# Residual product of an attention layer as four quadrant matmuls in two PSUM banks, with the last layer's output kept by field

## The chip, the core and the metric

The kernel runs on one core of a Trainium2 chip. The metric is the time of one execution on the device in microseconds (us), median of several; lower is better. The engines are TensorE (PE, with PEld for its weight loads), VectorE (DVE), ScalarE (ACT), GpSimd (POOL) and SyncE (SP, which here only issues DMAs). Each runs its own stream of instructions in order and waits for the others by semaphores. Everything is computed in fp32, and the trace shows each fp32 matmul as two passes over the same columns.

## The reference

A recommender with self-attention over 26 embedded fields of width 64, for 16384 examples:

```python
emb = emb_tables[jnp.arange(26), sparse_idx]            # (B, 26, 64)
att = emb
for l in range(3):                                      # H = 2 heads of 32
    q, k, v = (split_heads(att @ w[l]) for w in (Wq, Wk, Wv))
    out = softmax(q @ k.T) @ v                          # per example and head, 26 x 26
    att = relu(merge_heads(out) + att @ Wres[l])
h = relu(relu(concat(dense, emb) @ W1 + b1) @ W2 + b2)  # 1677 -> 256 -> 128
y = sigmoid(relu(X @ lin_W + lin_b) + concat(att, h) @ out_W)
```

## The kernel before

**Layout.** An iteration (a "turn") takes 256 examples as 128 pairs; there are 64 turns. An example of a pair has its 64 features on partitions 0 to 63, the other on partitions 64 to 127 (`halves`). The pairs are cut into 8 chunks of 16; a chunk has 16 x 26 = 416 columns. A unit is one chunk in one layer, so a turn has 24 units and the program 1536. `x0` holds the embeddings, `x` the output of layers 1 and 2, `x_end` that of layer 3, as [pair, field].

**Slots.** The order of work is written out: in slot s every engine does one stage of several units (`PROJ, SCORE, PROB, SPREAD, VALUE = 5, 4, 3, 2, 1`). PE's slot holds, in this order:

- the projections q and k of unit s+5 (L341, L343): four 64x64 matmuls of 416 columns, one in each quadrant of the array, into the banks `q_ps` and `k_ps`. They wait for the copies of the previous unit's keys (`qk_ready` from ACT, `k_rest_ready` from DVE);
- the values v of unit s+1 (L354): four matmuls of 128 columns with `x` as the weights;
- the residual of unit s (L364): one matmul of 416 columns whose weights are `Wres` twice on the diagonal of a 128x128 matrix, into the bank `o_ps`. It waits for `x_ready`, that is, until ACT has read unit s-1 out of `o_ps`;
- from slot 10 to 23 two products of the dense net's first layer (L383, L386); in slots 9, 11, ... 23 four transposes of gathered embeddings (L317); in slot 0 the dense net's second layer (L398), in slot 2 the product of `x_end` with the output weights (L407), in slot 3 the last products (L414 to L418);
- the scores of unit s+4 (L433) and, added onto the residual in `o_ps`, probabilities times values of unit s (L445): 16 matmuls of 104 columns each.

ACT's slot: q out of PSUM (L470), three of four key blocks (L473), exp (L478), v out of PSUM (L484), relu of `o_ps` into `x` or `x_end` (L504), and in some slots L512 and L519 (dense net), then the transposed embeddings into `x0` (L526), which stand last. DVE's slot: the fourth key block (L572), row maximum (L575), the 32x32 transposes of the probabilities (L579), subtraction (L582), row sum, reciprocal and normalization (L587 to L592), and in slots 3 and 4 the sigmoid's steps (L601 to L608). POOL gathers the embeddings (L293) and then copies `x0` into the layout of the dense net, `x_dnn` (L274), one chunk at a time, 32 copies a turn.

The eight PSUM banks are `q_ps, k_ps, v_ps, s_ps, o_ps, t_ps, d_ps, f_ps`. `d_ps` holds the dense net's first layer, `f_ps` its second and the outputs.

Of the kernel before, what the change touches and what calls it, by code (L numbers as in the profile page):

```python
# [25 lines left out]

CYCLE = PE_ROWS * FIELDS // 256
# [14 lines left out]
L2_SLOT, ATT_SLOT, FINAL_SLOT, SIGMOID_SLOT = 0, 2, 3, 4  # L42


def interacting_attention_recommender(nc, table, idx, offs, xt, wq, wk, wv, wr, w1, b1, w2, b2,
# [9 lines left out]
    with ctx:  # L55
# [6 lines left out]
        def sem(name):  # L62
# [3 lines left out]
        w_att = sb("w_att", [PE_ROWS, LAYERS, 2, PE_ROWS])  # L66
        w_qk = sb("w_qk", [PE_ROWS, LAYERS, PE_ROWS])
# [10 lines left out]
        pick = sb("pick", [PE_ROWS, 2])  # L78
# [8 lines left out]
        x_end = sb("x_end", [PE_ROWS, PAIRS, FIELDS])  # L87
# [23 lines left out]
        q_ps, k_ps, v_ps, s_ps, o_ps, t_ps, d_ps, f_ps = (  # L111
            bank(n) for n in ("q_ps", "k_ps", "v_ps", "s_ps", "o_ps", "t_ps", "d_ps", "f_ps"))
# [77 lines left out]

        def moved(it, s):
# [10 lines left out]
        def _(sp):  # L202
# [50 lines left out]
        def _(pool):  # L253
            pool.memset(w_att[:, :, :, :], 0.0).then_inc(w_zeroed, 1)
# [9 lines left out]
            def twins_of(it):  # L264
# [3 lines left out]
                for c in range(CHUNKS):  # L268
                    wait(pool, x0_ready, it * CHUNKS + (c + 1))
                    pool.sem_inc(cleared, 1)  # L270
                    for e in range(2):
                        twins = x0[halves[e], c, :, 0:FIELDS].rearrange("p n (i t) -> p t i n", t=2)
# [37 lines left out]
        def _(pe):  # L310
# [15 lines left out]
            def slot(it, s):  # L326
# [3 lines left out]
                if there:  # L330
# [316 lines left out]
```

## Time and profile before

| | |
|---|---|
| median of 3 runs | 8073.05 us (8073.0 to 8074.56) |
| the profiled execution | 8071.57 us |
| its span, first to last instruction | 8069.8 us |
| granted TensorE clock | 0.994 of full speed |
| busy: PE / PEld / DVE / ACT / POOL | 98% / 68% / 70% / 72% / 54% |
| PE's instructions | 135808 matmul passes |

The profile comes from one execution. A row of the timeline gives the start and the duration of an instruction or of a row of equal ones; matmul passes overlap in it, so the time that a piece of PE's work takes is read from its start to the start of the next piece, not from its duration.

### The profile page before, as it was taken

Reading aid. Unit: us, or ns where it says so; the run is one execution under the profiler, and the core shown is the slowest. Engines: PE = TensorE matmul, PEld = TensorE weight load, DVE = VectorE, ACT = ScalarE, POOL = GpSimd, SP = SyncE. Lnnn points to the kernel's source line nnn. Section 1 sums busy time; section 2 is a strip of 40 time slices with the busy share of each in tenths; the row PEclk is TensorE's granted clock in tenths of the full one; section 3 lists DMA queues with packets and bytes.
Section 4 is the critical chain, followed back from the end, with each engine's and each line's share of the span. In section 5 each row is a group of like instructions: output and inputs, shape, how many; then the busy total and the mean of one; then the engine's idle time right before and its main releaser. Section 6 shows DMA issues by size and latency. Waiting matters only on the chain.

```text
span 8069.8 us, 338688 instructions
## 1 busy us (share of the span) xinstructions
PE 7925.1 (98%) x135808; PEld 5495.3 (68%) x135808; DVE 5682.0 (70%) x10961; ACT 5808.6 (72%) x11649; POOL 4368.9 (54%) x5449
## 2 busy tenths in 40 slices
PE   7999999999999999999999999999999999999999
PEld 4666666666666666666666666666666666666666
DVE  5677677776777676767777677767676777767776
ACT  5677777777777677777777777767777777777776
POOL 7555555555555555555555555555555555555550
PEclk9999999999999999999999999999999999999999
DMA  3222222222222222222222222222222222222222
GB/s 76 64 69 68 65 69 66 68 68 64 70 67 68 66 67 69 67 65 68 68 67 69 64 69 67 67 65 68 68 68 65 68 67 67 69 64 70 67 67 52
DMA packets 411303, 540.48 MB, mean 67 GB/s; under 512 B 155241, under 2 KB 159798, under 8 KB 409654
## 3 DMA queue, kind: packets, MB, share of 16 engines
q1 hardware_dynamic: 303286, 409.64, 18.6%
q0 software_dynamic: 106496, 109.26, 7.7%
q8 instruction: 1112, 18.22, 1.0%
q14 instruction: 409, 3.35, 0.1%
HBM read 115.58 MB, written 0.07 MB: 14 GB/s over the span
## 4 chain that ended last, share of the span: by engine, by line
PE 97%; issue 1%; POOL 1%; DMA 0%; ACT 0%; DVE 0%; POOLq 0%; SPq 0%; DVEq 0%
PE v_ps L354 21%; PE s_ps L433 16%; PE q_ps L341 16%; PE o_ps L445 14%; PE o_ps L364 13%; PE d_ps L383 9%; PE t_ps L317 3%; PE f_ps L407 3%; POOL rows L293 1%; PE d_ps L386 1%; PE f_ps L398 1%; PE k_ps L343 1%; PE f_ps L418 0%; PE f_ps L416 0%; PE f_ps L414 0%
## 5 line engine op out<-in xcount | busy, mean ns | idle before, releaser
L293 POOL DMA_INDIRECT rows<-in_table,idx_now x3328 | 3167.0, 952 | 2945.6 <-PE t_ps L317 2029.7
L575 DVE TENSOR_REDUCE row_max<-s_ps 128x16 f32<-128x416 f32 x1536 | 908.0, 591 | 2158.4 <-PE s_ps L433 2114.7
L473 ACT ACTIVATE k_bd<-k_ps 32x416 f32<-32x416 f32 x4608 | 2341.8, 508 | 53.7
L354 PEld LDWEIGHTS v_ps<-w_att,x 128*128 128x128 f32 x12288 | 1493.9, 192 | 1014.8 <-issue 1014.8
L354 PE MATMUL v_ps<-w_att,x 128*128 128x128 f32 x12288 | 1789.6, 289 | 8.1 <-issue 8.1
L274 POOL COPY x_dnn<-x 64x208 f32<-64x208 f32 x2048 | 1182.3, 577 | 606.0 <-POOL x_dnn L274 397.1
L341 PE MATMUL q_ps<-x,w_qk 64*64 64x416 f32 x6144 | 1426.2, 537 | 58.6 <-issue 58.4
L433 PE MATMUL s_ps<-k_bd,q_sb 128*32 128x104 f32 x49152 | 1446.7, 256 | 0.0
L433 PEld LDWEIGHTS s_ps<-k_bd,q_sb 128*32 128x32 f32 x49152 | 1089.4, 109 | 516.1 <-issue 495.6
L343 PE MATMUL k_ps<-x,w_qk 64*64 64x416 f32 x6144 | 1426.6, 537 | 0.0
L445 PE MATMUL o_ps<-pt_bd,v_sb 128*32 128x104 f32 x49152 | 1398.0, 252 | 0.0
L364 PE MATMUL o_ps<-x,w_att 128*128 128x416 f32 x3072 | 1333.7, 516 | 0.6 <-ACT x_end L504 0.6
L445 PEld LDWEIGHTS o_ps<-pt_bd,v_sb 128*32 128x32 f32 x49152 | 1168.7, 109 | 7.2 <-issue 4.1
L504 ACT ACTIVATE x<-o_ps 128x416 f32<-128x416 f32 x1024 | 531.5, 519 | 866.3 <-PE o_ps L445 848.8
L579 DVE STREAM_TRANSPOSE pt_sb<-p_sb 128x512 f32<-128x512 f32 x1536 | 1076.7, 701 | 1.6 <-DMA pt_bd<-pt_sb 1.5
L470 ACT ACTIVATE q_sb<-q_ps 128x416 f32<-128x416 f32 x1536 | 795.9, 518 | 383.1 <-PE k_ps L343 382.2
L592 DVE TENSOR_TENSOR p_sb<-e_sb,row_inv 128x416 f32<-128x416 f32 x1536 | 932.7, 607 | 54.3 <-DVE row_inv L589 1.6
L572 DVE COPY k_bd<-k_ps 32x416 f32<-32x416 f32 x1536 | 901.0, 587 | 96.1 <-PE k_ps L343 48.9
L484 ACT ACTIVATE v_sb<-v_ps 128x512 f32<-128x512 f32 x1536 | 888.7, 579 | 6.8 <-PE v_ps L354 6.8
L383 PE MATMUL d_ps<-x_dnn,w_emb 128*128 128x256 f32 x3328 | 864.9, 379 | 15.0 <-POOL x_dnn L274 15.0
L478 ACT ACTIVATE e_sb<-e_sb 128x416 f32<-128x416 f32 x1536 | 846.1, 551 | 38.6 <-DVE e_sb L582 1.0
L587 DVE TENSOR_REDUCE row_sum<-e_sb 128x16 f32<-128x416 f32 x1536 | 868.3, 565 | 0.0
(50 smaller groups left out, 5109.6 us busy)
## 6 DMA issues: line engine op xcount, KB each, us to landing
pt_bd<-pt_sb SPq DMA_DIRECT2D x6144, 64.0 KB
rows<-in_table,idx_now POOLq DMA_INDIRECT x3328
x_all<-in_xt SPq DMA_DIRECT2D x64, 39.0 KB
idx_all<-in_idx SPq DMA_DIRECT2D x1, 1664.0 KB, 7.6
w_emb<-in_w SPq DMA_DIRECT2D x2, 832.0 KB
out<-result SPq DMA_DIRECT2D x64, 1.0 KB
w_sb<-in_w SPq DMA_DIRECT2D x1, 128.0 KB
w_qk<-in_wq SPq DMA_DIRECT2D x2, 48.0 KB, 6.3
```

What stands on the lines that cost most here:

```text
L274: pool.tensor_copy(x_dnn[halves[t], :, e, c, :], twins[:, t, :, :]).then_inc(x_dnn_ready, 1)
L293: pool.indirect_dma_start(out=rows[:, g, halves[e]], out_offset=None, in_=table, in_offset=bass.IndirectOffsetOnAxis(ap=idx_now[:, at:at + ...
L341: pe.matmul(q_ps[halves[e], 0:COLS], w_qk[halves[e], l, 0:EMB], src[halves[e], :, 0:FIELDS], start=True, stop=True)
L343: last = pe.matmul(k_ps[halves[e], 0:COLS], w_qk[halves[1 - e], l, EMB:], src[halves[1 - e], :, 0:FIELDS], start=True, stop=True)
L354: last = pe.matmul(v_ps[:, g * PE_ROWS:(g + 1) * PE_ROWS], src[:, 4 * g:4 * g + 4, :], w_att[:, l, 0, :], start=True, stop=True)
L364: pe.matmul(o_ps[:, 0:COLS], w_att[:, l, 1, :], source(l, c)[:, :, 0:FIELDS], start=True, stop=False, skip_group_check=True)
L383: last = pe.matmul(to, w1_emb[:, t, hidden], x_dnn[:, t, :, :, :].rearrange("p e c n -> p (e c n)"), start=t == 0, stop=False)
L433: last = pe.matmul(s_ps[FP * a:FP * a + FP, g * QCOLS:(g + 1) * QCOLS], q_sb[u % 2][:, p * FIELDS:p * FIELDS + FP], k_bd[u % 2][:, :, p * ...
L445: last = pe.matmul(o_ps[FP * b:FP * b + FP, g * QCOLS:(g + 1) * QCOLS], v_sb[u % VSLOTS][:, g, HD * b:HD * b + HD], pt_bd[u % BDSLOTS][:, ...
L473: last = act.activation(to, keys, ACT.Copy)
L579: dve.transpose(pt_sb[u2 % 2][:, :, :], p_sb[:, :, :]).then_inc(pt_done, 1)
L592: dve.tensor_tensor(p_sb[:, :, 0:FIELDS], e[:, :, :], row_inv[:, :].unsqueeze(2).to_broadcast(wide), ALU.mult).then_inc(p_ready, 1)
```

## The change

**Residual.** `Wres` is no longer laid on a diagonal. It stands with `Wq` and `Wk` as 64x64 blocks (`w_qkr`), and the residual is four 64x64 matmuls of 208 columns, one in each quadrant: r = 0 takes the chunk's first 8 pairs, r = 1 the last 8. `o_ps` has two banks, one for each r. With r = 1 each half of the array reads the other half's rows, so those pairs' two examples trade places at each layer; the product of probabilities and values takes its blocks accordingly (`of = b ^ (HEADS * r)`), and `pick` puts the places right at the end, with two matmuls instead of one. The four matmuls stand right behind the projections, ahead of the values, and with them the wait for `x_ready`.

**Banks.** `f_ps` is gone; its contents are in `d_ps`. The dense net's second layer moves from slot 0 to slot 1, and the first product of the dense net (slot 10) waits for `logit_ready`.

**Last layer.** `x_end` is [field, pair] instead of [pair, field]: ACT writes its elements 512 bytes apart, and L407 of before reads 128 elements in a row instead of 104 bytes apart.

**ACT.** The transposed embeddings are copied ahead of the relu, not last in the slot.

**POOL.** `x_dnn` is filled with 16 copies of two chunks instead of 32 of one.

```diff
-                u, n, there = unit(it, s)
-                if there:
-                    l, c = divmod(u, CHUNKS)
-                    wait(pe, x_ready, n)
-                    pe.matmul(o_ps[:, 0:COLS], w_att[:, l, 1, :], source(l, c)[:, :, 0:FIELDS], start=True, stop=False,
-                              skip_group_check=True)
+                u, n, there = unit(it, s)
+                if there:
+                    l, c = divmod(u, CHUNKS)
+                    wait(pe, x_ready, n)
+                    pe.sem_inc(pe_cleared, 1)
+                    for r in range(2):
+                        for e in range(2):
+                            rows_of = halves[e ^ r]
+                            pe.matmul(o_ps[halves[e], r, 0:SIDE], w_qkr[rows_of, l, 2, :], side(source(l, c)[rows_of, :, :], r),
+                                      start=True, stop=False, skip_group_check=True)
...
-L2_SLOT, ATT_SLOT, FINAL_SLOT, SIGMOID_SLOT = 0, 2, 3, 4
+L2_SLOT, ATT_SLOT, FINAL_SLOT, SIGMOID_SLOT = 1, 2, 3, 4
...
-                        last = pe.matmul(f_ps[FP * j:FP * j + FP, EXAMPLES:EXAMPLES + PAIRS], ow_att_sb[:, f, :], x_end[:, :, f],
+                        last = pe.matmul(d_ps[FP * j:FP * j + FP, EXAMPLES:EXAMPLES + PAIRS], ow_att_sb[:, f, :], x_end[:, f, :],
...
-                            last = pe.matmul(o_ps[FP * b:FP * b + FP, g * QCOLS:(g + 1) * QCOLS],
-                                             v_sb[u % VSLOTS][:, g, HD * b:HD * b + HD],
-                                             pt_bd[u % BDSLOTS][:, :, g * BLOCKS + b, 0:FIELDS], start=False, stop=True,
+                            r, q = divmod(g, QUADS // 2)
+                            of = b ^ (HEADS * r)
+                            last = pe.matmul(o_ps[FP * b:FP * b + FP, r, q * QCOLS:(q + 1) * QCOLS],
+                                             v_sb[u % VSLOTS][:, g, HD * of:HD * of + HD],
+                                             pt_bd[u % BDSLOTS][:, :, g * BLOCKS + of, 0:FIELDS], start=False, stop=True,
...
-                        to = x_end[:, c * CHUNK:(c + 1) * CHUNK, :]
-                    act.activation(to, o_ps[:, 0:COLS].rearrange("p (n f) -> p n f", f=FIELDS), ACT.Relu).then_inc(x_ready, 1)
+                        to = x_end[:, :, c * CHUNK:(c + 1) * CHUNK].rearrange("p f n -> p n f")
+                    act.activation(to.rearrange("p (r n) f -> p r n f", r=2),
+                                   o_ps[:, :, 0:SIDE].rearrange("p r (n f) -> p r n f", f=FIELDS), ACT.Relu).then_inc(x_ready, 1)
...
-                for c in range(CHUNKS):
-                    wait(pool, x0_ready, it * CHUNKS + (c + 1))
+                for c in range(0, CHUNKS, 2):
+                    wait(pool, x0_ready, it * CHUNKS + (c + 2))
...
-                            pool.tensor_copy(x_dnn[halves[t], :, e, c, :], twins[:, t, :, :]).then_inc(x_dnn_ready, 1)
-                            pool.wait_ge(x_dnn_ready, it * CHUNKS * 4 + (4 * c + 2 * e + t + 1))
+                            pool.tensor_copy(x_dnn[halves[t], :, e, c:c + 2, :].rearrange("p i c n -> p i (c n)"),
+                                             twins[:, t, :, :]).then_inc(x_dnn_ready, 1)
+                            pool.wait_ge(x_dnn_ready, it * CHUNKS * 2 + (2 * c + 2 * e + t + 1))
```

PE's order in one plain slot (no dense product, no transposes), first before, then after the change. Lines of the changed kernel are its own: L347 and L349 are the projections, L362 the residual, L372 the values, L446 the scores, L460 probabilities times values.

```order
L341 MATMUL q_ps<-x,w_qk 64x416
L343 MATMUL k_ps<-x,w_qk 64x416
L341 MATMUL q_ps<-x,w_qk 64x416
L343 MATMUL k_ps<-x,w_qk 64x416
L354 MATMUL v_ps<-w_att,x 128x128 x4
L364 MATMUL o_ps<-x,w_att 128x416
L433 MATMUL s_ps<-k_bd,q_sb 32x104 x16
L445 MATMUL o_ps<-pt_bd,v_sb 32x104 x16
```

```order
L347 MATMUL q_ps<-x,w_qkr 64x416
L349 MATMUL k_ps<-x,w_qkr 64x416
L347 MATMUL q_ps<-x,w_qkr 64x416
L349 MATMUL k_ps<-x,w_qkr 64x416
L362 MATMUL o_ps<-x,w_qkr 64x208 x4
L372 MATMUL v_ps<-w_v,x 128x128 x4
L446 MATMUL s_ps<-k_bd,q_sb 32x104 x16
L460 MATMUL o_ps<-pt_bd,v_sb 32x104 x16
```

The residual has moved ahead of the values, next to the other products that use the array in quadrants; the four groups around it keep their order.

ACT's order in a slot with transposes, before and after. L526 with `t_ps` and L504 with `o_ps` of before are L514 and L526 of the changed kernel.

```order
L470 ACTIVATE q_sb<-q_ps 128x416
L473 ACTIVATE k_bd<-k_ps 32x416 x3
L478 ACTIVATE e_sb<-e_sb 128x416
L484 ACTIVATE v_sb<-v_ps 128x512
L504 ACTIVATE x<-o_ps 128x16x26
```

```order
L485 ACTIVATE q_sb<-q_ps 128x416
L488 ACTIVATE k_bd<-k_ps 32x416 x3
L493 ACTIVATE e_sb<-e_sb 128x416
L499 ACTIVATE v_sb<-v_ps 128x512
...
L514 ACTIVATE x<-t_ps 128x16x26
L526 ACTIVATE x<-o_ps 128x16x26
```

In the rows of before the copy of `t_ps` (L526) follows as the next instruction behind L504; now it stands ahead of the relu.

## Rows read from the trace of the kernel before

**Rows 1.** The page, parts 1 and 4: busy time; last chain by engine.

```profile
PE 7925.1 (98%) x135808; PEld 5495.3 (68%) x135808; DVE 5682.0 (70%) x10961; ACT 5808.6 (72%) x11649; POOL 4368.9 (54%) x5449
...
PE 97%; issue 1%; POOL 1%; DMA 0%; ACT 0%; DVE 0%; POOLq 0%; SPq 0%; DVEq 0%
```

**Rows 2.** Timeline, PE, slot 4: start us, duration us, engine, line, operation.

```profile
4101.93 0.56 PE L341 MATMUL q_ps<-x,w_qk 64*64 64x416 f32 x1
...
4101.95 0.56 PE L343 MATMUL k_ps<-x,w_qk 64*64 64x416 f32 x1
4102.33 0.51 PE L341 MATMUL q_ps<-x,w_qk 64*64 64x416 f32 x1
...
4102.79 1.16 PE L354 MATMUL v_ps<-w_att,x 128*128 128x128 f32 x8
...
4104.58 0.92 PE L433 MATMUL s_ps<-k_bd,q_sb 128*32 128x104 f32 x32
4105.32 0.90 PE L445 MATMUL o_ps<-pt_bd,v_sb 128*32 128x104 f32 x32
4106.14 0.56 PE L341 MATMUL q_ps<-x,w_qk 64*64 64x416 f32 x1
```

**Rows 3.** Timeline, PE, the residual in slot 0 and what follows it.

```profile
4081.00 0.86 PE L364 MATMUL o_ps<-x,w_att 128*128 128x416 f32 x2
4081.70 1.03 PE L398 MATMUL f_ps<-h,w_sb 128*128 128x256 f32 x4
```

**Rows 4.** Timeline, ACT, slot 4; in brackets idle before and its releaser.

```profile
4102.07 0.52 ACT L504 ACTIVATE x<-o_ps 128x416 f32<-128x416 f32 x1 [1.24 <-PE o_ps L445]
4102.93 0.52 ACT L470 ACTIVATE q_sb<-q_ps 128x416 f32<-128x416 f32 x1 [0.34 <-PE k_ps L343]
...
4105.48 0.58 ACT L484 ACTIVATE v_sb<-v_ps 128x512 f32<-128x512 f32 x1
4106.28 0.52 ACT L504 ACTIVATE x<-o_ps 128x416 f32<-128x416 f32 x1 [0.22 <-PE o_ps L445]
```

**Rows 5.** Timeline, PE, slot 2: the product of x_end, first and last rows.

```profile
4091.25 3.59 PE L407 MATMUL f_ps<-x_end,ow_att_sb 128*32 128x128 f32 x50
...
4094.61 0.47 PE L407 MATMUL f_ps<-x_end,ow_att_sb 128*32 128x128 f32 x2
```

**Rows 6.** Timeline, DVE, slots 3 to 6.

```profile
4101.35 0.59 DVE L575 TENSOR_REDUCE row_max<-s_ps 128x16 f32<-128x416 f32 x1 [1.41 <-PE s_ps L433]
...
4105.57 0.59 DVE L575 TENSOR_REDUCE row_max<-s_ps 128x16 f32<-128x416 f32 x1 [0.17 <-PE s_ps L433]
...
4110.14 0.59 DVE L572 COPY k_bd<-k_ps 32x416 f32<-32x416 f32 x1
4110.75 0.59 DVE L575 TENSOR_REDUCE row_max<-s_ps 128x16 f32<-128x416 f32 x1
...
4114.59 0.59 DVE L575 TENSOR_REDUCE row_max<-s_ps 128x16 f32<-128x416 f32 x1
```

**Rows 7.** Timeline, PE, the first projection of slot 6.

```profile
4110.82 0.53 PE L341 MATMUL q_ps<-x,w_qk 64*64 64x416 f32 x1 [0.40 <-issue]
```

**Rows 8.** One line (L592, DVE): durations min/median/max in ns, over the run.

```profile
L592 DVE TENSOR_TENSOR p_sb<-e_sb,row_inv x1536: 592/592/975, 66.5 to 8047.2; 128x416 f32<-128x416 f32 x192
```

**Rows 9.** Timeline, POOL: two of the copies into x_dnn, slot 4.

```profile
4105.18 0.57 POOL L274 COPY x_dnn<-x 64x208 f32<-64x208 f32 x1 [0.16 <-POOL x_dnn L274]
4105.91 0.55 POOL L274 COPY x_dnn<-x 64x208 f32<-64x208 f32 x1 [0.17 <-POOL x_dnn L274]
```

**Rows 10.** Timeline, first PE in slot 0, then ACT in the same slot.

```profile
4079.14 0.56 PE L341 MATMUL q_ps<-x,w_qk 64*64 64x416 f32 x1
...
4080.41 0.53 ACT L526 ACTIVATE x<-t_ps 128x416 f32<-128x416 f32 x1
```

**Rows 11.** Groups by line: busy us, mean ns of one, idle before.

```profile
L557 DVE COPY pick<-ident 32x2 f32<-32x2 f32 x4 | 0.9, 218 | 0.1
L559 DVE COPY ow_att_sb<-ow_in 64x26 f32<-64x26 f32 x2 | 0.4, 190 | 0.1
```

More of the change, by code:

```diff
@@ L77, in interacting_attention_recommender @@
         lb_sb = sb("lb_sb", [2, 1])
-        pick = sb("pick", [PE_ROWS, 2])
+        pick = sb("pick", [PE_ROWS, 2, 2])
         ident = sb("ident", [PE_ROWS, PE_ROWS])
@@ L108, in interacting_attention_recommender @@
         result = sb("result", [2, PAIRS])
-        q_ps, k_ps, v_ps, s_ps, o_ps, t_ps, d_ps, f_ps = (
-            bank(n) for n in ("q_ps", "k_ps", "v_ps", "s_ps", "o_ps", "t_ps", "d_ps", "f_ps"))
+        q_ps, k_ps, v_ps, s_ps, t_ps, d_ps = (bank(n) for n in ("q_ps", "k_ps", "v_ps", "s_ps", "t_ps", "d_ps"))
+        o_ps = ctx.enter_context(nc.psum_tensor("o_ps", [PE_ROWS, 2, 512], fp32))
+        main_at = EXAMPLES + PAIRS
         w_zeroed = sem("w_zeroed")
@@ L189, in source, with side @@
             return x[:, c, :, :] if l else x0[:, c, :, :]
+        def side(pairs, r):
+            return pairs[:, r * (CHUNK // 2):(r + 1) * (CHUNK // 2), 0:FIELDS]
         def moved(it, s):
@@ L394, in slot @@
                     wait(pe, h1_ready, i + 2)
-                    wait(pe, logit_ready, i + 1)
                     for k in range(2):
-                        last = pe.matmul(f_ps[:, 0:EXAMPLES], w2_sb[:, k, :], h1[:, k, :, :], start=k == 0, stop=k == 1)
+                        last = pe.matmul(d_ps[:, 0:EXAMPLES], w2_sb[:, k, :], h1[:, k, :, :], start=k == 0, stop=k == 1)
                     last.then_inc(l2_done, 1)
                 if there and u == ATT_SLOT:
-                    pe.wait_ge(ow_ready, 6)
+                    pe.wait_ge(ow_ready, 14)
                     wait(pe, x_ready, (i + 1) * UNITS)
@@ L489, in slot @@
                     wait(act, att_done, i + 2)
-                    act.activation(att_sb[:, :], f_ps[:, EXAMPLES:EXAMPLES + PAIRS], ACT.Copy).then_inc(att_ready, 1)
+                    act.activation(att_sb[:, :], d_ps[:, EXAMPLES:EXAMPLES + PAIRS], ACT.Copy).then_inc(att_ready, 1)
                 if there and s % UNITS == FINAL_SLOT:
                     wait(act, final_done, i + 1)
-                    act.activation(lin[:, :], f_ps[0:2, 0:PAIRS], ACT.Relu, bias=lb_sb[:, 0:1]).then_inc(lin_ready, 1)
+                    act.activation(lin[:, :], d_ps[0:2, 0:PAIRS], ACT.Relu, bias=lb_sb[:, 0:1]).then_inc(lin_ready, 1)
+                for i, c in embedded(it, s):
+                    wait(act, xt_done, i * CHUNKS + (c + 1))
+                    wait(act, x_dnn_ready, (i * CHUNKS + (c // 2 * 2 + 2 - CHUNKS)) * 2)
+                    first = c * COLS % PE_ROWS
+                    act.activation(x0[:, c, :, 0:FIELDS], t_ps[:, first:first + COLS].rearrange("p (n f) -> p n f", f=FIELDS),
+                                   ACT.Copy).then_inc(x0_ready, 1)
                 u, n, there = unit(it, s)
@@ L518, in slot @@
                     wait(act, l2_done, i + 2)
[L519 removed]
+                    act.activation(h2[:, :, :].rearrange("p e n -> p (e n)"), d_ps[:, 0:EXAMPLES], ACT.Relu,
                                    bias=b2_sb[:, 0:1]).then_inc(h2_ready, 1)
[L522 to L527 removed]
                 i, there = turn(it, s, back=1)
@@ L556, in weigh @@
                     part = slice(FP * j, FP * j + FP)
-                    dve.tensor_copy(pick[part, :], ident[part, FP * j:FP * j + 2]).then_inc(ow_ready, 1)
+                    dve.tensor_copy(pick[part, 0, :], ident[part, FP * j:FP * j + 2]).then_inc(ow_ready, 1)
+                    for e in range(2):
+                        dve.tensor_copy(pick[part, 1, e:e + 1], ident[part, FP * j + 1 - e:FP * j + 2 - e]).then_inc(ow_ready, 1)
                 for e in range(2):
```

48 lines of the change are left out of this document (22 added, 26 removed).

## The prediction

> **What bounds the kernel now.** I read the page's busy times and the chain that ended last first. PE is busy 98% of the span and is 97% of the last chain; no other engine is above 72% [rows 1]. So the time is PE's own work, and only a change of that work, or a new wait in it, counts. Then I read one plain slot of PE in the timeline, as times between starts. Slot 4 runs from 4101.93 to 4106.14, 4.21 us. Its projections take 0.40 us from the first four matmuls to the second four, and 0.46 us from those to the values (4101.93, 4102.33, 4102.79) [rows 2]. The scores take 0.74 us (4104.58 to 4105.32). The residual is best read where a product of the same shape of array follows it: 0.70 us, from 4081.00 to 4081.70 [rows 3], so 0.35 us for each of its two passes over 416 columns. Last I read ACT and DVE in the same slots for their slack: ACT waits 0.22 and 0.34 us in slot 4 [rows 4], while DVE does not wait at all from 4105.57 to 4114.59 (its rows follow one another), and PE's 0.40 us of "issue" at 4110.82 ends just after DVE's key copy (4110.14 + 0.59 = 4110.73) [rows 6, 7]. That is the one place of a turn where DVE already sets the pace.
>
> **Residual, gain.** It leaves 0.70 us per unit. The new one streams half as many columns, in four quadrants at once. That four quadrants run at once is in the trace: q and k start 0.02 us apart (4101.93 to 4101.95) and a set of four takes 0.40 us, not four times 0.35 [rows 2]. Two passes of 208 columns stream for 2 x 0.175 = 0.35 us. To this I add 0.05, since the first set of the projections takes 0.40 and not 0.35: weights that come behind a wait are not in the array yet. The leave from quadrants to the full array (0.46 - 0.35 = 0.11 us) is paid once before and once after. So 0.40 us against 0.70: 0.30 x 1536 = 461 us off. Bounds: 0.35 us (all weights preloaded) gives 538, 0.50 us gives 307.
>
> **Residual, the wait.** It now waits for `x_ready` 0.75 us after the slot's first projection instead of 1.85 us. Behind it on PE stand the values and all else. ACT starts the relu at 4102.07, 0.14 us into the slot, and ends 0.66 in [rows 4]. A handover costs 0.09 us: DVE's copy ends at 4110.73, PE's projection that waits for it starts at 4110.82 [rows 6, 7]. That makes 0.75, the moment at which PE's array comes free (0.40 + 0.35). I take no stall; the upper bound of 0.50 us above has 0.10 for it. The cover is thin: whatever delays the relu now delays PE.
>
> **ACT's pace.** From q's copy to the end of v's copy ACT needs 4102.93 to 4106.06, 3.13 us [rows 4]. q's copy starts 1.00 us into the slot, so the relu could start 4.13 in, or up to 0.1 earlier since ACT's instructions overlap. It is due at 3.91 + 0.14 = 4.05 in the shorter slot: level. In slot 0 it is late. There ACT still has the dense net's work of slot 23, and q's copy comes next once the `t_ps` copy of 4080.41 is gone from there, 1.27 after the slot's start of 4079.14 [rows 10]. The relu starts at 1.27 + 3.13 - 0.1 = 4.30, due 4.05: the second layer's 0.87 us, which covered this, has moved to slot 1. Price 0.25 x 64 = 16 us. The move of the `t_ps` copy costs nothing: it stands behind transposes that end a whole score and value product before the relu, except in slot 9.
>
> **Last layer kept by field.** The 52 passes of L407 run four at a time: 4094.61 - 4091.25 = 3.36 us for the first 50, 0.269 us per four [rows 5]. The scores, equally 32 columns wide, take 0.74 / 8 = 0.092 us per four of 104 columns, with contiguous reads [rows 2]; for 128 columns 0.114. So 13 x (0.269 - 0.114) = 2.0 us per turn, 129 us in all. The same effect is in the Trainium skill (SBUF — State Buffer, "Door 1: The DMA port swizzle"): accesses that leave a 16-byte line each time pay. The trace agrees for PE's reads, 0.269 against 0.114 us. By that rule ACT's writes into `x_end` should pay as well.
>
> These writes are now 512 bytes apart. The nearest row is DVE's: 26 elements written 128 bytes apart take 190 ns, two elements written side by side take 218 ns [rows 11]. So the far writes cost no more than the fixed part, and I take 0.52 us for ACT unchanged; the other end is a rival.
>
> **The pick.** One matmul of 128 columns becomes two of 64. They stream as long; what can come on top is two more weight loads, at 0.05 us each as above: 0.1 x 64 = 7 us.
>
> **DVE takes some back.** It does not get shorter. From the row maximum of slot 3 (4101.35, which waited 1.41 us for PE) to the end of slot 5's key copy (4110.73) are 9.38 us, 0.17 of them idle, so 9.21 of work [rows 6]. The projections of slot 6 follow 0.09 later, at +9.30. PE alone would be there at 0.58 + 2 x 4.21 = 9.00 before and 0.58 + 2 x 3.91 = 8.40 after. The stall grows by 0.90 - 0.30 - 0.17 (the idle that before also lay in it) = 0.43 us per turn. Afterwards DVE needs 3.84 us per slot (4110.75 to 4114.59), just under PE's 3.91.
>
> **POOL's copies.** DVE's normalization takes 592 ns and at most 975 [rows 8], the long ones while POOL copies (0.57 us each, one per 0.73 us [rows 9]). Copies of two chunks are fewer and longer, and a DVE instruction that meets one waits longer. No row shows a long one. Bounds: -0.1 (fewer copies) to +1.0 us per turn; I take 0.32, nearer the rows of short ones. With DVE's 0.43 that is 0.75 x 64 = 48 us back. The copies end by slot 7 and are first needed in slot 10, so their latency is covered. The other moved waits (`logit_ready` at slot 10, the second layer in slot 1) have slots between them and their source.
>
> **Sum.** 8069.8 - 461 - 129 + 16 + 7 + 48 = 7551 us of span; with the 1.8 us around it 7553, which I give as 7552. The profiled execution lies 1.5 us under the median shown, so no correction is needed. About 0.2%, 16 us, is what a measurement of this kernel can tell from no change.
>
> **Rivals.**
>
> (a) The wait eats more. If the relu comes 0.10 us late in every slot, through ACT's pace or a longer handover, the residual costs 0.50: 154 us more, 7706. For it: two margins that come out level. Against it: ACT's overlap is left over. Chance 0.14.
>
> (b) Strided writes on ACT. They cost as PE's far reads do, 0.269 / 128 = 2.1 ns per element: with 0.17 us for the fixed part (0.52 less 416 at 0.35 / 416), 416 x 2.1 ns + 0.17 = 1.04 us instead of 0.52. The relu of 8 slots in each turn ends 0.52 us later with no cover left: 0.52 x 512 = 266 us, 7818. Against it: DVE's rows. The Trainium skill's rule on 16-byte lines, named above, speaks for it. Chance 0.09.
>
> (c) The same mechanism on the other side: slower than before once the strided relu takes more than 0.52 + 519 / 512 = 1.53 us, 3.7 ns per element; at 5 ns per element (2.25 us) it adds 886 us, 8438. No row shows such a price. Chance 0.03.
>
> (d) The change does not do what it says: quadrants of different rows that write one bank (r = 0 has two) run one after the other. The Trainium skill (TensorEngine Tiling (Array Packing), "Gotcha 1: PSUM Pressure") says that row tiles cannot write the same bank at once. Here q's two matmuls are such a pair, both in `q_ps`, and start 0.01 us apart. Taken as a rule of pairs, the residual costs two sets, 0.70 + 0.05, and the time is 7552 + 0.35 x 1536 = 8090. Chance 0.02.
>
> (e) DVE and POOL take nothing back and the weights are preloaded: 7552 - 77 - 48 = 7427. Chance 0.06.
>
> **How the numbers follow.** The forecast has 0.66. Range: 7450 to 7820. It takes in (a) and (b), and of (e) what lies near the forecast; left out are (c), (d) and the far end of (e), 0.1 together. Faster by over 0.2%: forecast, (a), (b), (e), 0.95. Slower: (c) and half of (d), 0.04. Within 0.2%: 0.01.
>
> **What would show it.** Right: a plain slot of 3.9 us; the residual's start 0.75 us after the first projection and 0.40 us before the leave; L407's successor done in about 1.5 us; slot 5 with 1 us of PE idle behind the key copy. Wrong: rows of the `x_end` relu longer than 0.52 us; PE or PEld waiting for ACT's relu in many slots; residual matmuls of one r starting 0.17 us apart; DVE's normalization well over 1 us. A lower granted TensorE clock would also be wrong, as nothing here idles PE longer than before.

## The result, and the profile after

| | before | after |
|---|---|---|
| median (4 runs each, same chip) | 8073.02 us (8071.86 to 8074.56) | 7893.94 us (7882.42 to 7897.8) |
| span of the profiled execution | 8069.8 us | 7890.5 us |
| granted TensorE clock | 0.994 | 0.99 |

The ratio is 0.9776 with a 95% interval of 0.9759 to 0.9793: faster by 2.2%. Forecast were 7552 us, 6.5%, and the range ended at 7820. So the direction is right, and two thirds of the gain are missing. The granted TensorE clock fell as well, from 0.994 to 0.99, which the prediction named as a sign of being wrong; where it fell is shown below.

The page of the changed kernel, parts 1 and 4 (busy time; last chain by engine), to be held against [rows 1]:

```profile
PE 7529.8 (95%) x145152; PEld 5350.0 (68%) x145152; DVE 5770.5 (73%) x10969; ACT 6027.2 (76%) x11649; POOL 4195.5 (53%) x4425
...
PE 87%; ACT 6%; issue 4%; POOL 2%; DVE 1%; DMA 0%; POOLq 0%; DVEq 0%; SPq 0%
```

PE has 395 us less to do, but it is now idle 5% of the time, where it was 2%. ACT, which was not in the last chain at all, is 6% of it. Three more views name the place. Part 5 of the page, groups by line (busy us, mean ns of one, then idle before and its releaser):

```profile
L526 ACT ACTIVATE x<-o_ps 128x416 f32<-128x416 f32 x1024 | 531.8, 519 | 603.8 <-PE o_ps L460 589.8
L526 ACT ACTIVATE x_end<-o_ps 128x416 f32<-128x416 f32 x512 | 461.8, 902 | 570.5 <-PE o_ps L460 566.6
```

The groups of PE, for the product that reads `x_end`:

```profile
L417 PE MATMUL d_ps<-x_end,ow_att_sb 128*32 128x128 f32 x3328 | 110.8, 275 | 0.7 <-ACT h L542 0.7
```

The list of waits (sum in us, count, longest):

```profile
PE o_ps L362 <- ACT x_end L526: 129.9, 489, 1.1
```

The same relu of the same 416 elements takes 519 ns into `x` and 902 ns into `x_end`, and PE's residual waits for the latter 489 times, nearly once for each of the 512 units of the last layer. L417, which reads `x_end`, is short as forecast.

**A plain slot.** Timeline of PE, slot 8 (start us, duration us), a plain slot as the one that [rows 2] show of before:

```profile
4022.20 0.56 PE L347 MATMUL q_ps<-x,w_qkr 64*64 64x416 f32 x1
...
4022.60 0.51 PE L347 MATMUL q_ps<-x,w_qkr 64*64 64x416 f32 x1
...
4023.00 0.58 PE L362 MATMUL o_ps<-x,w_qkr 64*64 64x208 f32 x8
4023.51 1.16 PE L372 MATMUL v_ps<-w_v,x 128*128 128x128 f32 x8
4024.60 0.92 PE L446 MATMUL s_ps<-k_bd,q_sb 128*32 128x104 f32 x32
4025.34 0.90 PE L460 MATMUL o_ps<-pt_bd,v_sb 128*32 128x104 f32 x32
4026.17 0.56 PE L347 MATMUL q_ps<-x,w_qkr 64*64 64x416 f32 x1
```

It takes 3.97 us instead of 4.21. The residual starts 0.80 us after the first projection (forecast 0.75), and the values come 0.51 later: 0.40 for its eight matmul passes, as forecast, and the 0.11 of the leave. All four quadrants do run at once: the trace has the four matmuls of the first pass start between 4023.00 and 4023.02. But the residual adds 0.45 to the slot, not 0.40.

**A slot of the last layer.** Slot 17, ACT and PE together; the bracket gives idle time before the instruction and what released it:

```profile
4066.30 0.56 PE L347 MATMUL q_ps<-x,w_qkr 64*64 64x416 f32 x1
...
4066.44 0.90 ACT L526 ACTIVATE x_end<-o_ps 128x416 f32<-128x416 f32 x1 [1.09 <-PE o_ps L460]
...
4066.70 0.51 PE L347 MATMUL q_ps<-x,w_qkr 64*64 64x416 f32 x1
...
4067.49 0.58 PE L362 MATMUL o_ps<-x,w_qkr 64*64 64x208 f32 x8 [0.26 <-ACT x_end L526]
4068.00 1.16 PE L372 MATMUL v_ps<-w_v,x 128*128 128x128 f32 x8
```

The relu starts 0.14 us into the slot, ends at 4067.34, and PE starts the residual 0.15 later, at +1.19 instead of +0.80. ACT was idle for 1.09 us before it: ACT has time enough, it is the place in the slot that is late.

**Slots 4 and 5.** DVE, POOL and PE before the first projection of slot 6, the place of [rows 6, 7]:

```profile
4010.64 1.04 DVE L610 TENSOR_TENSOR p_sb<-e_sb,row_inv 128x416 f32<-128x416 f32 x1
4011.60 0.98 DVE L623 TENSOR_SCALAR denom<-expneg 2x128 f32<-2x128 f32 x1
4012.61 0.94 DVE L626 RECIPROCAL result<-denom 2x128 f32<-2x128 f32 x1
4013.58 0.59 DVE L590 COPY k_bd<-k_ps 32x416 f32<-32x416 f32 x1
...
4014.27 0.53 PE L347 MATMUL q_ps<-x,w_qkr 64*64 64x416 f32 x1 [1.52 <-issue]
4014.28 0.56 PE L349 MATMUL k_ps<-x,w_qkr 64*64 64x416 f32 x1
...
4010.32 0.91 POOL L279 COPY x_dnn<-x 64x416 f32<-64x416 f32 x1 [0.17 <-POOL x_dnn L279]
4011.39 1.10 POOL L279 COPY x_dnn<-x 64x416 f32<-64x416 f32 x1 [0.17 <-POOL x_dnn L279]
```

PE is idle 1.52 us there, against 0.40 before, and this turn is one of the short ones: slot 5 took 5.55 us in it, while its median is 6.25 with 2.2 us idle (see the next rows). DVE's normalization took 1.04 us in this slot instead of 0.59, and its addition to 2x128 elements 0.98 us, while POOL copied two chunks at a time.

**The clock in slot 6.** Behind this wait the granted TensorE clock falls to half, its lower level of 1.2 GHz, in some turns. Here are the first projection and the values of slot 6 in two turns, after the same idle time, and then the two slots as windows (start:end, length, PE busy and its passes, granted clock, DMA share, GB/s):

```profile
3037.82 0.53 PE L347 MATMUL q_ps<-x,w_qkr 64*64 64x416 f32 x1 [2.21 <-issue]
...
3039.03 1.16 PE L372 MATMUL v_ps<-w_v,x 128*128 128x128 f32 x8
...
3158.86 0.53 PE L347 MATMUL q_ps<-x,w_qkr 64*64 64x416 f32 x1 [2.22 <-issue]
...
3160.36 2.07 PE L372 MATMUL v_ps<-w_v,x 128*128 128x128 f32 x8
...
3037.82:3041.68 3.86, 3.86 (x88) 1.00 0.16 39
3158.86:3164.27 5.41, 5.41 (x88) 0.68 0.22 56
```

Call a turn ordinary if the program's loop does not end in it; from the second turn on there are 54. In 22 of them slot 6 has a stretch at half clock and takes 5.3 to 5.5 us; in the other 32 it takes 3.86 to 4.02. The 22 cost 34 us in all. Before the change no ordinary turn has it (PE idled 0.40 us ahead of slot 6 there); in the experiments below it comes in none of E2, E3, E6, E7, E11, E12 and E14, in 14 turns of E1, 27 of E5, 5 of E8 (whose stall lies within slot 6) and 38 of E9. All kernels with the long copies of POOL have it except E7, which takes 0.94 us off the same wait.

**All slots of a turn.** Mean time from one slot's first projection to the next, in us, read from the timeline over the 60 whole turns; the last columns are experiments below (E3: quadrants alone, E5: relu by field, E9: relu covered, E12: all changes of order).

```
slot   before  after   E3     E5     E9     E12
 0      5.08   4.38   4.20   4.15   4.15   4.08
 2      7.79   5.60   7.58   5.55   5.80   5.64
 4      4.21   4.01   3.97   4.02   4.47   3.86
 5      5.23   6.40   5.29   6.41   6.56   4.64
 6      4.76   4.73   4.19   4.86   5.10   4.61
 8      4.21   3.97   3.97   3.97   3.96   4.41
11      5.51   5.27   5.27   5.27   5.17   5.17
13      5.51   5.40   5.39   5.39   5.20   5.22
17      5.51   5.66   5.29   5.29   5.32   5.27
18      5.08   5.22   4.84   4.84   4.77   4.73
turn  124.70 121.98 119.75 119.45 119.01 116.60
```

The rows to look at are 17 and 18. In layers 1 and 2 (slots 8, 11) the change makes a slot 0.24 us shorter; slots 17 to 23, where a residual at +1.19 waits for the last layer's relu, are 0.14 us longer than before. Slot 0 waits in the same way. (The means of slots 5 and 6 also hold the turns, one in seven, in which the program's loop ends. There the two slots together take 16.3 us before and 14.0 after, against 8.9 and 10.5 in ordinary turns.)

### The profile page after: what moved, and what is told of

It reads as the page before. It is cut to its first block, busy times and chain, and to the rows that moved or that the text cites. A ratio compares the mean times of both kernels' runs of the same rounds, so it can differ in the third digit from the quotient of the medians.

```text
span 7890.5 us, 355312 instructions
## 1 busy us (share of the span) xinstructions
PE 7529.8 (95%) x145152; PEld 5350.0 (68%) x145152; DVE 5770.5 (73%) x10969; ACT 6027.2 (76%) x11649; POOL 4195.5 (53%) x4425
## 4 chain that ended last, share of the span: by engine, by line
PE 87%; ACT 6%; issue 4%; POOL 2%; DVE 1%; DMA 0%; POOLq 0%; DVEq 0%; SPq 0%
PE v_ps L372 21%; PE s_ps L446 16%; PE o_ps L460 14%; PE q_ps L347 11%; PE o_ps L362 10%; PE d_ps L395 9%; ACT x_end L526 6%; PE t_ps L323 3%; POOL rows L299 2%; PE d_ps L417 1%; PE d_ps L398 1%; PE d_ps L408 1%; PE d_ps L431 0%; PE k_ps L349 0%; POOL x_dnn L279 0%
## 5 line engine op out<-in xcount | busy, mean ns | idle before, releaser
L372 PEld LDWEIGHTS v_ps<-w_v,x 128*128 128x128 f32 x12288 | 1509.2, 193 | 474.8 <-issue 474.8
L372 PE MATMUL v_ps<-w_v,x 128*128 128x128 f32 x12288 | 1804.6, 291 | 0.0
L347 PE MATMUL q_ps<-x,w_qkr 64*64 64x416 f32 x6144 | 1429.6, 538 | 147.9 <-issue 145.9
L446 PE MATMUL s_ps<-k_bd,q_sb 128*32 128x104 f32 x49152 | 1443.9, 257 | 0.0
L349 PE MATMUL k_ps<-x,w_qkr 64*64 64x416 f32 x6144 | 1430.4, 538 | 0.0
L460 PE MATMUL o_ps<-pt_bd,v_sb 128*32 128x104 f32 x49152 | 1390.6, 252 | 0.2 <-issue 0.2
L446 PEld LDWEIGHTS s_ps<-k_bd,q_sb 128*32 128x32 f32 x49152 | 1089.6, 110 | 320.4 <-issue 176.6
L279 POOL COPY x_dnn<-x 64x416 f32<-64x416 f32 x1024 | 978.4, 956 | 413.0 <-POOL x_dnn L279 188.2
L460 PEld LDWEIGHTS o_ps<-pt_bd,v_sb 128*32 128x32 f32 x49152 | 1167.0, 109 | 4.3 <-issue 1.7
L362 PEld LDWEIGHTS o_ps<-x,w_qkr 64*64 64x64 f32 x12288 | 376.4, 132 | 1087.8 <-issue 1087.3
L362 PE MATMUL o_ps<-x,w_qkr 64*64 64x208 f32 x12288 | 901.8, 359 | 143.6 <-ACT x_end L526 129.9
L610 DVE TENSOR_TENSOR p_sb<-e_sb,row_inv 128x416 f32<-128x416 f32 x1536 | 996.3, 649 | 54.3 <-DVE row_inv L607 1.6
L526 ACT ACTIVATE x<-o_ps 128x416 f32<-128x416 f32 x1024 | 531.8, 519 | 603.8 <-PE o_ps L460 589.8
L526 ACT ACTIVATE x_end<-o_ps 128x416 f32<-128x416 f32 x512 | 461.8, 902 | 570.5 <-PE o_ps L460 566.6
```

The costliest lines, as they stand in the source:

```text
L279: pool.tensor_copy(x_dnn[halves[t], :, e, c:c + 2, :].rearrange("p i c n -> p i (c n)"), twins[:, t, :, :]).then_inc(x_dnn_ready, 1)
L347: pe.matmul(q_ps[halves[e], 0:COLS], w_qkr[halves[e], l, 0, :], src[halves[e], :, 0:FIELDS], start=True, stop=True)
L349: last = pe.matmul(k_ps[halves[e], 0:COLS], w_qkr[halves[1 - e], l, 1, :], src[halves[1 - e], :, 0:FIELDS], start=True, stop=True)
L362: pe.matmul(o_ps[halves[e], r, 0:SIDE], w_qkr[rows_of, l, 2, :], side(source(l, c)[rows_of, :, :], r), start=True, stop=False, skip_group_ ...
L372: last = pe.matmul(v_ps[:, g * PE_ROWS:(g + 1) * PE_ROWS], src[:, 4 * g:4 * g + 4, :], w_v[:, l, :], start=True, stop=True)
L446: last = pe.matmul(s_ps[FP * a:FP * a + FP, g * QCOLS:(g + 1) * QCOLS], q_sb[u % 2][:, p * FIELDS:p * FIELDS + FP], k_bd[u % 2][:, :, p * ...
```

## The experiments

Each kernel was run four times and is timed against seven runs of the kernel before on the same chip, which had medians of 8072.48 to 8073.84 us. Edits are to the changed kernel unless said otherwise.

| | edit | median us | ratio, 95% interval |
|---|---|---|---|
| E4 | before, with only `x_end` by field | 7950.68 | 0.9849 (0.9833 to 0.9866) |
| E1 | `x_end` by pair again | 7834.85 | 0.9706 (0.9689 to 0.9722) |
| E5 | `x_end` by field, relu goes through it by field | 7722.82 | 0.9566 (0.9550 to 0.9581) |
| E2 | POOL copies of one chunk again | 7811.13 | 0.9678 (0.9662 to 0.9694) |
| E3 | E1 and E2: the quadrants alone | 7763.61 | 0.9616 (0.9600 to 0.9633) |
| E7 | without DVE's last reciprocal | 7802.69 | 0.9665 (0.9649 to 0.9682) |
| E8 | DVE's key copy later | 7836.03 | 0.9708 (0.9692 to 0.9724) |
| E9 | relu covered by other work | 7704.87 | 0.9547 (0.9531 to 0.9563) |
| E6 | E5 and E2 | 7637.29 | 0.9460 (0.9444 to 0.9476) |
| E11 | E6 and E8 | 7603.18 | 0.9414 (0.9398 to 0.9430) |
| E14 | E6 and E9 | 7602.69 | 0.9418 (0.9402 to 0.9434) |
| E12 | E6, E8 and E9 | 7561.02 | 0.9368 (0.9353 to 0.9384) |

### The layout of x_end

The theory after the result: ACT's far writes cost 0.38 us per relu, and this shows only because the residual now waits for it early. The rival: something else in the last layer's slots. Three kernels tell them apart: the layout alone, everything but the layout, and the layout with the far steps moved from the write to the read.

**E4**, the kernel before with the layout alone:

```diff
-        x_end = sb("x_end", [PE_ROWS, PAIRS, FIELDS])
+        x_end = sb("x_end", [PE_ROWS, FIELDS, PAIRS])
...
-ow_att_sb[:, f, :], x_end[:, :, f],
+ow_att_sb[:, f, :], x_end[:, f, :],
...
-                        to = x_end[:, c * CHUNK:(c + 1) * CHUNK, :]
+                        to = x_end[:, :, c * CHUNK:(c + 1) * CHUNK].rearrange("p f n -> p n f")
```

> The kernel before with only the field layout of x_end: the residual still waits for the relu 1.85 us into the slot. Theory A (the far store costs only where the wait is early): relu rows of 0.90 us, all hidden; the product of x_end saves 2.0 us a turn: 8073 - 128 = 7945 us. Theory B (a relu of 0.90 us costs 0.39 us in 8 slots wherever the wait stands): 8073 - 128 + 200 = 8145 us.

Measured: 7950.68 us, 122 us less than before. Its page has the slow relu, too (group by line):

```profile
L504 ACT ACTIVATE x_end<-o_ps 128x416 f32<-128x416 f32 x512 | 463.7, 906 | 651.6 <-PE o_ps L445 646.0
```

906 ns, and it costs nothing: slots 17 to 22 take 5.51 and 5.08 us as before, since there PE comes to `x_ready` 1.85 us into the slot. Slot 2 falls from 7.79 to 5.74 us.

**E1**, the same lines turned back in the changed kernel:

```diff
-        x_end = sb("x_end", [PE_ROWS, FIELDS, PAIRS])
+        x_end = sb("x_end", [PE_ROWS, PAIRS, FIELDS])
...
-                        to = x_end[:, :, c * CHUNK:(c + 1) * CHUNK].rearrange("p f n -> p n f")
+                        to = x_end[:, c * CHUNK:(c + 1) * CHUNK, :]
```

> The changed kernel with the last layer's output kept as [pair, field] again; quadrant residual, its early wait and the long copies stay. Theory A (the far store of the last layer's relu, 0.90 us instead of 0.52, delays the residual in 8 slots of a turn): those slots get 0.39 us shorter, 3.1 us a turn, and the product of x_end goes back to about 3.5 us, 2.0 more a turn; 1.1 x 64 = 70 us below the changed kernel, about 7824 us. Theory B (the quadrant residual is slow in itself, the relu's length does not matter): only the 2.0 us come back, about 8020 us.

Measured: 7834.85 us. It gives up the gain of slot 2 (7.58 us) and still is 59 us faster than the changed kernel: in this company the layout costs more than it brings. (Some 12 us of the 59 are the clock: slot 6 ran at half clock in 14 ordinary turns instead of 22.)

**E5** keeps the layout and only has ACT go through both sides field by field in the last layer. Its writes then lie side by side, 8 pairs at a time, and its reads of `o_ps` are 104 bytes apart:

```diff
+                    order = "p r n f" if l + 1 < LAYERS else "p r f n"
-                    act.activation(to.rearrange("p (r n) f -> p r n f", r=2),
-                                   o_ps[:, :, 0:SIDE].rearrange("p r (n f) -> p r n f", f=FIELDS), ACT.Relu).then_inc(x_ready, 1)
+                    act.activation(to.rearrange(f"p (r n) f -> {order}", r=2),
+                                   o_ps[:, :, 0:SIDE].rearrange(f"p r (n f) -> {order}", f=FIELDS), ACT.Relu).then_inc(x_ready, 1)
```

> The changed kernel, its last relu running through the same elements field by field: writes go to eight neighbours in a row, reads of PSUM take steps of 104 bytes. Theory A (the far writes are what costs 0.39 us): relu rows of 0.52 us and 3.1 us a turn less, about 7694 us. Theory B (far steps cost the same in PSUM as in SBUF, or it is the pattern's many short runs): rows stay at 0.90 us, 7894 us.

Measured: 7722.82 us, 171 less than the changed kernel, from the loop order of one instruction. Its group by line:

```profile
L527 ACT ACTIVATE x_end<-o_ps 128x416 f32<-128x416 f32 x512 | 264.8, 517 | 493.2 <-PE o_ps L460 486.7 <-issue 6.5
```

The relu takes 517 ns, and slots 17 to 23 and 0 lose 0.23 to 0.38 us each, 2.69 us together; times 64 turns that is 172 us, the whole difference. (Slot 6 takes 0.13 us more in the mean, with five more turns at half clock.) So the far steps are dear on the side of the write into SBUF and free on the side of the read from PSUM.

### POOL's copies and DVE's key copy

**E2** takes the copies of one chunk back (32 a turn), with the counts of `x_dnn_ready` that belong to them:

```diff
-                for c in range(0, CHUNKS, 2):
+                for c in range(CHUNKS):
...
-                            pool.tensor_copy(x_dnn[halves[t], :, e, c:c + 2, :].rearrange("p i c n -> p i (c n)"),
-                                             twins[:, t, :, :]).then_inc(x_dnn_ready, 1)
+                            pool.tensor_copy(x_dnn[halves[t], :, e, c, :], twins[:, t, :, :]).then_inc(x_dnn_ready, 1)
```

> The changed kernel with GpSimd's 32 short copies a turn instead of 16 long ones. Theory A (VectorE instructions that meet a long copy wait for it, and VectorE sets the pace around slot 5): VectorE was busy 87 us longer in the normalization and in the sigmoid's addition; most of it comes back, about 7825 us, and slot 5 falls from 6.4 to about 5.4 us. Theory B (VectorE has slack enough, the 6.4 us of slot 5 come from loading instructions at the loop's end): no change, 7894 us.

Measured: 7811.13 us, 83 less. The median of slot 5 goes from 6.25 to 4.74 us. Slot 6 falls from 4.73 to 4.13 in the mean: away from half clock it takes 3.9 us in both kernels, but the 22 ordinary turns at half clock are gone, and with them 34 of the 83 us. So the long copies cost twice, by the longer wait and by the clock behind it. The longest normalization is 986 ns instead of 1380, and the 2x128 addition takes 569 ns in the mean instead of 915.

**E7** leaves out DVE's last reciprocal, so that the output is 1 + exp(-logit) instead of its inverse.

```diff
-                    dve.tensor_scalar(denom[:, :], expneg[:, :], 1.0, None, ALU.add).then_inc(denom_ready, 1)
-                    wait(dve, denom_ready, i + 1)
+                    dve.tensor_scalar(result[:, :], expneg[:, :], 1.0, None, ALU.add).then_inc(result_ready, 1)
-                    dve.reciprocal(result[:, :], denom[:, :]).then_inc(result_ready, 1)
```

> The changed kernel without the sigmoid's reciprocal: the output is 1 + exp(-logit). VectorE has 0.94 us less in slot 4. Theory A (VectorE sets the pace of slot 5): slot 5 gets 0.94 us shorter, 60 us in all, 7834 us. Theory B (slot 5 is long for the loop's end alone): 7894 us.

Measured: 7802.69 us, 91 less. The median of slot 5 goes from 6.25 to 5.27 us, that is by the 0.94 us of the reciprocal and its gap: DVE sets PE's pace there one for one. In the mean over the turns slot 5 falls by 0.80 and slot 6 by 0.60 (4.73 to 4.13), together about the 1.42 us of 91 / 64. What slot 6 gives is the clock: none of its ordinary turns is at half clock here, and those 22 cost 34 us in the changed kernel.

**E8** leaves DVE's work whole and moves the key copy in its stream: from the front of the next slot to behind the subtraction of this one, where it comes ahead of the normalization and of the sigmoid's steps:

```diff
-                u, n, there = unit(it, s + PROJ)
-                if there:
-                    wait(dve, qk_done, n + 1)
-                    wait(dve, s_done, n - 1)
-                    to, keys = key_block(u, 3)
-                    dve.tensor_copy(to, keys).then_inc(k_rest_ready, 1)
...
                                       ALU.subtract).then_inc(sub_done, 1)
+                u, n, there = unit(it, s + 1 + PROJ)
+                if there:
+                    wait(dve, qk_done, n + 1)
+                    wait(dve, s_done, n - 1)
+                    to, keys = key_block(u, 3)
+                    dve.tensor_copy(to, keys).then_inc(k_rest_ready, 1)
```

> The changed kernel with VectorE's key copy behind the subtraction instead of behind the normalization and the sigmoid: the same instructions, but PE's projections wait for a copy that is done some 1.5 us earlier. Theory A (VectorE is only late at this one point, it has slack in the slots around): slot 5 falls from 6.4 to about 4.6 us, 115 us in all, 7780 us. Theory B (VectorE's total work in slots 3 to 8 is the limit): the stall moves to the scores, 7870 us or more.

Measured: 7836.03 us, 58 less, between the two theories. Slot 5 falls to 4.59 us, but slot 6 rises to 5.66: part of the stall came back one step later, in the scores, which now wait for DVE's subtraction. From its list of waits:

```profile
PEld s_ps L446 <- DVE e_sb L594: 86.5, 53, 2.1
PE s_ps L446 <- DVE e_sb L594: 78.3, 58, 1.9
```

**E3**, E1 and E2 together, leaves of the change only the quadrants and what they bring along.

> The changed kernel with both the pair-major x_end and GpSimd's short copies: what is left is the quadrant residual with its early wait. Theory A (the two extra costs are independent of each other and of the residual): 7894 - 59 - 83 = 7752 us, a residual of 0.45 us in each slot (0.25 less than before), slot 17 at about 5.27 us. Theory B (both remedies remove the same stall): not below about 7805 us.

Measured: 7763.61 us, 309 less than before. 24 slots at 0.25 us less are 6.0 us per turn, 384 us; the turn got 4.95 us shorter. Of the missing 1.05 us, 0.35 are in slots 0 and 1, where the second layer has moved: the prediction's late relu of slot 0, priced there at 0.25. Some of the rest is in slots 13 to 15, 21 to 23 and 7. There the relu of `o_ps` starts 0.17 to 0.24 us into the slot instead of 0.14 (medians over the run), and PE's residual at 0.83 to 0.91 instead of 0.80. In slot 7 ACT comes straight from its earlier work and is itself late. In the others it was idle 0.9 to 1.0 us ahead of the relu, although PE's last matmul stands at the same place against the slot's start as in slots where the relu is in time; no row names a cause, and it stays open.

### A cover for the relu

**E9** changes the order so that the relu has work of PE beside it: PE does probabilities times values of a unit ahead of the scores, and ACT the relu ahead of the copy of v.

```diff
-                u, n, there = unit(it, s + SCORE)
-                if there:
-                    wait(pe, qk_ready, n + 1)
...
                 u, n, there = unit(it, s)
...
+                u, n, there = unit(it, s + SCORE)
+                if there:
+                    wait(pe, qk_ready, n + 1)
...
-                u, n, there = unit(it, s + VALUE)
-                if there:
-                    wait(act, v_done, n + 1)
...
+                u, n, there = unit(it, s + VALUE)
+                if there:
+                    wait(act, v_done, n + 1)
```

The moved blocks are whole: the scores stand behind probabilities times values, the copy of v behind the relu.

> The changed kernel with the far store, but PE does probabilities times values ahead of the scores and ACT the relu ahead of the values' copy, so that the relu has 0.74 us more before the residual wants it. Theory A (the relu's handover costs 0.39 us in 8 slots and 0.05 us in all others): 3.1 + 1.2 us a turn less, about 7620 us; relu rows stay at 0.90 us. Theory B (the residual's 0.45 us are its own streams and loads, and the swap makes VectorE, which now gets the scores last, late): 3.1 us a turn at most, above 7700 us.

Measured: 7704.87 us, 189 less than the changed kernel. Timeline of PE, slot 18 of E9:

```profile
3949.56 0.56 PE L347 MATMUL q_ps<-x,w_qkr 64*64 64x416 f32 x1
...
3950.31 0.53 PE L362 MATMUL o_ps<-x,w_qkr 64*64 64x208 f32 x8
3950.77 1.16 PE L372 MATMUL v_ps<-w_v,x 128*128 128x128 f32 x8
```

With `x_ready` long there, the residual starts at +0.75 and the values 0.46 later: the residual costs 0.35 us and not 0.45, the lower bound of the prediction. Of the 0.10, 0.05 are the handover; the weight loads show the other 0.05. In E9 the first four run 0.35 us ahead of their matmuls, beside the projections; in slot 8 of the changed kernel they come only with them, at 4023.00:

```profile
3949.96 0.15 PEld L362 LDWEIGHTS o_ps<-x,w_qkr 64*64 64x64 f32 x4 [0.20 <-issue]
...
4022.97 0.24 PEld L362 LDWEIGHTS o_ps<-x,w_qkr 64*64 64x64 f32 x8 [0.56 <-issue]
```

The relu into `x_end` still takes 904 ns, and PE waits for it 4.0 us in the whole run instead of 129.9. Slots 0 and 17 to 23 gain 3.2 us per turn, slots 1, 3 and 7 to 16 together 1.0. Slots 2, 4, 5 and 6 take 1.2 back; the scores end later in the slot there, and with them DVE, whose work begins at the row maximum, starts later. Of the 1.2 the 0.37 of slot 6 are the clock: 38 ordinary turns are at half clock there instead of 22, which is 25 us. What is left is 2.97 us, 190 us in 64 turns. The number is that of theory B. The residual's price went as theory A says, and VectorE's lateness, which theory B names, and the clock, which neither has, took part of it back.

### Together

Do the gains add? **E6** is E5 with E2:

> The changed kernel with both small mends: the last relu runs field by field (171 us by itself) and GpSimd copies one chunk at a time (83 us by itself). Theory A (independent costs): 7894 - 171 - 83 = 7640 us. Theory B (they overlap): above 7670 us.

They do: 7894 - 171 - 83 = 7640, measured 7637.29 us, with no ordinary turn at half clock in slot 6. **E11** is E6 with E8's key copy:

> Both small mends and VectorE's key copy behind the subtraction. Theory A (a lag of VectorE left in slots 4 to 6 is shorter than what the scores' bank can absorb): slots 5 and 6 fall from 9.4 to about 8.9 us, 7610 us. Theory B (the stall only moves to the scores, as with the long copies): within 10 us of the two mends, 7640 us.

Measured: 7603.18 us, 34 less. **E14** is E6 with E9's order ("the last" in its text is E12):

> As the last, without the move of VectorE's key copy. Theory A (with the scores at the slot's end the key copy comes later against the projections that wait for it, so its place matters more here): slots 4 to 6 are about 1 us longer than with the move, 60 us more, about 7560 us. Theory B (its place does not matter): equal within 10 us.

Measured: 7602.69 us, 35 less, where 77 were expected. **E12** has everything:

> The three mends, and probabilities times values ahead of the scores with the relu ahead of the values' copy. Theory A (the residual costs 0.35 us in an array that need not wait, as measured with the far store: plain slots of 3.87 us, 4.73 with a dense product): 2.2 us a turn less, 0.3 back from VectorE's later scores: about 7500 us. Theory B (VectorE now sets the pace in all plain slots): above 7560 us.

Measured: 7561.02 us, the fastest of all, 4.2% under the changed kernel and 6.3% under the one before, but 60 us over what was expected of it. Part 4 of its page, the last chain by engine:

```profile
PE 82%; DVE 6%; issue 5%; DMA 3%; POOL 2%; SPq 2%; ACT 0%; DVEq 0%; POOLq 0%; ACTq 0%
```

And the largest of PE's waits for another engine's work:

```profile
PE o_ps L446 <- DMA pt_bd<-pt_sb: 107.8, 155, 1.9
```

A new wait stands where the old one was. Probabilities times values stands earlier in PE's slot and so meets the spreading of the probabilities, whose source is DVE: in slots 6 to 8, where DVE is behind after the sigmoid, PE waits for these DMAs (slot 8: 4.41 us instead of 3.97). These waits sum to 98 us in slots 6 to 8. Slots 10, 11, 18 and 19 have the 4.73 and 5.17 us that were expected, so the time is above the 7560 us of theory B, but not for its reason: DVE does not set the pace in all plain slots.

## Why the prediction was wrong

**Right.** PE bounds the kernel, and its work falls as computed. The four quadrants run at once, in 0.40 us behind a wait and 0.35 without one; rival (d) is out (r = 0's two matmuls start within 0.02 us), and with it the reading of the Trainium skill's rule on row tiles and banks (TensorEngine Tiling (Array Packing), "Gotcha 1: PSUM Pressure") by which r = 0's two matmuls, on different columns of the array, would have gone one after the other. The field layout gains 122 us by itself (E4) where 129 was forecast for L407. The Trainium skill's rule on 16-byte lines (SBUF — State Buffer, "Door 1: The DMA port swizzle") holds for PE's reads: 275 ns of mean duration per pass in L417 against 442 in E1.

**The step that failed most: "I take 0.52 us for ACT unchanged".** It rested on two small copies of DVE [rows 11]: another engine, 26 elements, steps of 128 bytes. They are too short to show a price per element over the fixed part. The relu into `x_end` takes 0.90 us: (902 - 170) / 416 = 1.8 ns per element, with the prediction's 170 ns of fixed part, close to the 2.1 ns that the same case's PE rows give [rows 5] and from which rival (b) was worked out. Rival (b) was the mechanism, priced at 0.52 us and 266 us; measured are 0.38 us and 171 us (E5). It had a chance of 0.09. The better row was in the trace: [rows 5] were long, had the same data and far steps, and the Trainium skill's rule spoke for them. The trace agrees with that rule for ACT's writes: 902 ns against 517 in E5. What the rule does not say, E5 shows: ACT's reads of PSUM 104 bytes apart cost nothing.

**The wait: "I take no stall".** The handover of 0.09 us was DVE's to PE [rows 6, 7]. From ACT's relu to PE's residual it is 0.14 to 0.15: in slot 17 from 4067.34 to 4067.49, and in slot 8 by 0.80 - 0.14 - 0.52. So a margin that came out level was 0.05 us short: 0.05 x 1536 = 77 us if it is so in every slot, half of rival (a). (In slot 6 it is not so: PE comes later than the relu there.)

**POOL's copies.** Their term was 0.32 us per turn, between bounds of -0.1 and +1.0. Against E2 the medians of slot 5 give 1.50, and the whole run 83 us or 1.3 per turn, of which 20 us were counted: outside the bounds. Not only the normalization met the long copies but the two-row addition behind it as well (544 ns before, 915 after). The Trainium skill (SBUF — State Buffer, "Who interferes with whom") has DVE and GpSimd share a pair of ports that one holds for a whole instruction; the trace agrees in that POOL's copies of 0.96 us go with a normalization of up to 1380 ns, and those of 0.57 us with one of up to 986. DVE's own term was near: 0.43 forecast, 0.31 in slots 5 and 6 of E2 when PE's slot is taken as 3.91 us, as forecast, and 0.20 with the 3.97 us measured.

**The clock.** That "nothing here idles PE longer than before" contradicts the prediction's own sum, in which DVE's stall grows by 0.43 us per turn, and the sum has no term for what a longer idle time does to the clock. PE idles 2.2 us ahead of slot 6 in the median turn, and in 22 of 54 ordinary turns the slot runs in part at half clock: 34 us, which are in the 83 us of the long copies and not beside them.

**The account.** 7552 + 171 (far writes) + 77 (handover) + 63 (long copies, 34 of it by the clock) - 8 (DVE, 0.43 less 0.31) + 18 (late relus of slots 7 and 13 to 15, 0.28 us x 64) = 7873. The other 21 us up to 7894 are not assigned. The 171 and the 83 are measured, each by one edit and both by E6; the 77 and the 18 are worked out from starts in the timeline, and no run takes them away alone. One working of the prediction is off without weight for the time: in rival (c) 1.53 us are 3.3 ns per element, not 3.7, once the 0.17 us of fixed part are taken off.

**The range** failed for the same reason: three costs were put on the side of rivals with small chances, or near the low end of their bounds, as if only one could come. (b) at 0.09, part of (a) at 0.14 and a dear POOL all came together. (a) and (b) hang on one thing, which the prediction names itself: the wait had lost its cover ("the cover is thin"). POOL's cost is apart from it. It comes by DVE's key copy (E7, E8), and E6 shows that the two add.

## What to carry to other kernels

When a wait is moved ahead of the work that covered it, price every instruction that now stands before it anew, at its longest form: a slow store that was free (E4, 906 ns, no cost) was then worth 171 us. Where one side of a copy must have far steps, let the loop order put them on the side where they are free and the neighbours on the other; it is one line, and here it was worth 171 us where the layout itself gave 122. And if two margins come out level, count the handover from the engine that really gives it, and give the case in which several thin covers fail together its own chance. A longer wait of PE may cost more than itself: look at the granted clock of the slot behind it.

## What the runs showed of the hardware

- ACT's store of 416 fp32 elements into SBUF 512 bytes apart takes 902 ns, in neighbours of 8 it takes 517, and its read of PSUM 104 bytes apart adds nothing to that (517 ns).
- ACT to PE takes 0.14 us from the end of ACT's instruction to the start of the matmul that waited (slot 8 of the changed kernel), DVE to PE 0.09 (slot 6 of before).
- Quadrant matmuls behind a wait cost 0.05 us more than such whose semaphore was there before (0.40 against 0.35 for 2 passes of 208 columns in four quadrants); their weights are loaded with them and not ahead (changed kernel against E9).
- Fewer and longer copies on POOL lengthen DVE's instructions beside them: the same data in 16 copies instead of 32 cost 83 us here.
- After 2.2 us of PE idle the granted clock fell to half, 1.2 GHz, within slot 6 in some turns and in others not; eight matmul passes of the values took 2.07 us instead of 1.16, the slot 5.4 instead of 3.86.
